# Graph attention and a two-of-eight expert layer: four statistics moved from the first choice to the second

**Trace summary.** The page is one execution under the profiler, slowest core; times in us unless marked ns, Lnnn a source line. Parts: engine busy times, 40 slices in busy tenths (PEclk is TensorE's granted clock), DMA queues, the critical chain, the costliest instruction groups (busy, mean ns, idle before and its releaser), DMA issues.

```text
span 502.3 us, 12145 instructions
## 1 busy us (share of the span) xinstructions
PE 329.2 (66%) x3468; PEld 301.3 (60%) x3468; DVE 433.6 (86%) x1346; ACT 321.5 (64%) x729; POOL 300.5 (60%) x286
## 2 busy tenths in 40 slices
PE   1665849494847556341029999999999999992000
PEld 1464839393746545230018999999999999991000
DVE  5788899999998989998808999999999899993995
ACT  3688687878787938016927776777777677671500
POOL 2000047677777777776722778787787877777500
PEclk9988978787979797755559999999999999997555
DMA  7507354951414111111724556776444444515599
GB/s 216 168 20 275 109 201 126 161 167 49 136 39 136 39 53 38 48 53 43 136 44 71 104 99 102 112 102 104 102 98 86 88 88 95 83 50 212 193 348 304
DMA packets 101299, 59.00 MB, mean 117 GB/s; under 512 B 63803, under 2 KB 92384, under 8 KB 100724
## 3 DMA queue, kind: packets, MB, share of 16 engines
q1 hardware_dynamic: 83856, 36.63, 30.9%
q0 software_dynamic: 8640, 16.87, 11.9%
q10 hardware_dynamic: 8740, 4.72, 3.1%
HBM read 25.85 MB, written 23.94 MB: 99 GB/s over the span
## 4 chain that ended last, share of the span: by engine, by line
POOL 32%; PE 20%; issue 19%; DVE 16%; ACT 8%; DMA 3%; POOLq 1%; SPq 0%; DVEq 0%; ACTq 0%
POOL expert_out L401 22%; POOL expert_rows L389 10%; DVE X L1140 6%; PE bank L637 5%; PE bank L628 4%; ACT S L443 4%; PE bank L612 3%; PE bank L619 3%; PE bank L653 2%; DVE S L846 2%; ACT S L450 1%; PE bank L646 1%; DMA wf<-expert_out 1%; DVE stats L804 1%; ACT xn L421 1%
## 5 line engine op out<-in xcount | busy, mean ns | idle before, releaser
L401 POOL DMA_INDIRECT expert_out<-y_sb,tag x142 | 158.0, 1113 | 60.8 <-issue 43.0
L564 ACT ACTIVATE S<-bank,b1T,inv 128x256 f32<-128x256 f32 x284 | 137.0, 563 | 61.0 <-PE bank L736 60.5
L389 POOL DMA_INDIRECT expert_rows<-pack_even,target_even x64 | 69.5, 1086 | 85.7 <-DVE target_even L935 67.1
L750 PE MATMUL bank<-w2h,adj_sb 128*128 x568 | 100.1, 219 | 1.7 <-DVE hl L1115 1.6
L752 PE MATMUL bank<-w2h,hl 128*128 x568 | 99.8, 219 | 0.0
L751 PE MATMUL bank<-w2l,adj_sb 128*128 x568 | 99.8, 219 | 0.0
L734 PE MATMUL bank<-xT,w1h 128*128 128x256 f16 x284 | 78.1, 275 | 30.4 <-DMA xT<-expert_rows 30.4
L1115 DVE SCALAR_TENSOR_TENSOR hl<-S,scale,adj_sb 128x1024 f16<-128x1024 f32 x71 | 91.2, 1284 | 2.5
L389 POOL DMA_INDIRECT expert_rows<-pack_odd,target_odd x64 | 69.3, 1082 | 26.2 <-issue 21.0
L1113 DVE TENSOR_SCALAR adj_sb<-S,scale 128x1024 f16<-128x1024 f32 x71 | 62.2, 876 | 18.8 <-ACT S L564 16.8
L735 PE MATMUL bank<-xT,w1h 128*128 128x256 f16 x284 | 78.1, 275 | 0.0
(11 more groups left out here) (169 smaller groups left out, 673.8 us busy)
## 6 DMA issues: line engine op xcount, KB each, us to landing
adj_sb<-in_adj_dram SPq DMA_DIRECT2D x8, 1024.0 KB, 6.1
X<-in_x_dram SPq DMA_DIRECT2D x8, 512.0 KB
wf<-expert_out SPq DMA_DIRECT2D x4, 1024.0 KB, 8.9
out_dram<-X ACTq DMA_DIRECT2D x16, 256.0 KB, 4.5
expert_out<-y_sb,tag POOLq DMA_INDIRECT x142
wf<-in_L_ffn_W_dram SPq DMA_DIRECT2D x1, 2048.0 KB, 11.7
xT<-expert_rows SPq DMA_TRANSPOSE x71
tag<-expert_rows SPq DMA_DIRECT2D x71, 1.0 KB
```

The costliest lines, as they stand in the source:

```text
L389: pool.indirect_dma_start(rows_d[:, :], bass.IndirectOffsetOnAxis(ap=targets[b % 2][:, c, t:t + 1], axis=0), packs[b % 2][:, c, t, :], Non ...
L401: pool.indirect_dma_start(y_d[:, :], bass.IndirectOffsetOnAxis(ap=tag[:, s % TS, half, :].bitcast(U32), axis=0), y_sb[:, s % YR, half * P: ...
L564: ins = act.activation(hid[:, k, c * T:(c + 1) * T], Z[k][c // 2][:, (c % 2) * T:(c % 2 + 1) * T], ACT.Gelu, bias=b1T[:, bass.ds(e * C + c ...
L750: pe.matmul(y, hh[:, u % 4, at], hi, start=(c == 0), stop=False)
```

**Old kernel.**

| what | value |
|---|---|
| median of three executions | 505.55 us |
| the profiled execution's own time | 503.99 us |
| its span | 502.3 us |
| mean granted TensorE clock | 0.841 |
| VectorE (DVE) busy | 433.6 us, 86% |
| TensorE (PE) busy | 329.2 us, 66% |
| ScalarE (ACT) busy | 321.5 us, 64% |
| GpSimd (POOL) busy | 300.5 us, 60% |
| GpSimd idle before the even scatters of rows (L389), of it on VectorE's targets (L935) | 85.7 us, 67.1 us |

**Reference program.**

```python
# x: (32, 256, 128) f32, adj: (32, 256, 256) int32
x = x + gnn(layernorm(x), adj, W, a)       # masked attention over each graph's 256 nodes
x = x + ffn(layernorm(x), Wg, bg, W1, b1, W2, b2)

def ffn(x, ...):
    gate_logits = xf @ Wg + bg             # 8 experts
    top_w, top_i = top_k(gate_logits, 2)   # the two choices
    top_w = softmax(top_w)
    for e in range(8):
        h = gelu(xf @ W1[e] + b1[e])       # 128 -> 512
        out = out + w_dense[:, e:e + 1] * (h @ W2[e] + b2[e])
```

**Patch.** The four statistics of tiles 0 to 3 of batch i + 2 leave the front of `first_choice` and go between the first four steps of `second_choice`. Those of tiles 4 to 7 stay between the steps of the first choice. The wait for the load of X (`s_x`) stays where it was.

```diff
                 if b is not None:
                     dve.wait_ge(s_x, b * 16 + 16)
                     dve.sem_inc(s_vturn, 1)
-                    for t in range(4):
-                        dve.bn_stats(stats[:, 0, t, :], X[:, bass.ds(b * BT + t, 1), :])
                 dve.wait_ge(s_lg, l + 1)
...
-            def second_choice(l):
+            def second_choice(l, b=None):
                 rout(dve.scalar_tensor_tensor(lg[:, :, :], oh1[:, :, :], REJECT, lg[:, :, :], ALU.mult, ALU.add))
-                choose(oh2, m2, f2, None, 0)
+                choose(oh2, m2, f2, b, 0)
...
                 if l is not None:
                     first_choice(l, i + 2 if more else None)
-                    second_choice(l)
+                    second_choice(l, i + 2 if more else None)
```

**Estimate beforehand.** The prediction took VectorE to set the pace where the change acts: emptying the front gains about zero, and the second choice's longer steps add 4 x 0.25 = 1.0 us to 505.55 us, giving 506.5 us, range 505.4 to 507.3.

**Effect.** Change in run time: +0.74%.

| | before | after |
|---|---|---|
| median, executions beside each other | 506.22 us (504.77 to 507.19, 6) | 510.20 us (509.88 to 511.21, 6) |
| the profiled execution's own time | 503.99 us | 509.94 us |
| its span | 502.3 us | 508.2 us |
| mean granted TensorE clock | 0.841 | 0.830 |

The change makes the kernel slower: ratio 1.0074, 95% interval 1.0048 to 1.0100, or 3.7 us, with 2.4 to 5.1 us in the interval. The two traces differ by more, 5.9 us, because the profiled execution of before was a quick one, 503.99 us; of 28 later executions of that kernel none was as quick (median 506.31 us, from 504.28 to 508.51).

What follows compares the result with a forecast made beforehand.

Steps and rivals of the forecast that it cites:

- The front gave nothing back: Ahead of the bias add (L898): taking 0.86 us of statistics away only lengthens the wait for the logits, gain about zero.
- The four steps grow by about 0.25 us a round: In the second choice: a statistic beside each of four steps lengthens them by about 0.23 to 0.27 us in sum.
- The sum, 4 x 0.25 us and nothing else: Over four batches: the longer steps pass to the end without slack, +1.0 us on 505.55 us, about 506.5 us.
- VectorE idle for under 1 us in a round: In a steady batch: VectorE sets the pace, with about 24.2 us of it and under 1 us idle.
- The way named for the other side: Gate matmuls come earlier beside idle VectorE: 0.86 less 0.25 us, four times, 2.4 us, 503.1 us; faster by over 0.2%: 0.06.

**Why the prediction was right about the direction and wrong about the size.**

**The front gave nothing back: right.** The forecast held that the four statistics ahead of the logits stood in the shadow of TensorE's gate matmuls, so that taking 0.86 us away would only lengthen VectorE's wait. The add starts 0.03 to 0.04 us behind the last gate matmul before and after. With the front emptied and nothing added the kernel took 507.4 us beside 506.3 us, ratio 1.0023 with 1 inside the interval; with the front kept and the second choice filled it was as slow as after the change, 509.9 us. It holds for the clock that these kernels had: with spare matmuls that kept the clock up, the add waited for the statistics, 0.22 us behind the last gate matmul in the third round, and with the front emptied the stretches ahead of the second to fourth round's add were 0.10 to 0.18 us shorter.

**The four steps grow by about 0.25 us a round: right.** The forecast read 0.23 to 0.27 us from the first choice's filled steps against the second's unfilled ones. From the bias add to the row maxima the four rounds grew from 8.38, 8.39, 8.44 and 8.39 us to 8.65, 8.67, 8.81 and 8.68 us, 1.21 us in all where 1.0 was said.

**The sum, 4 x 0.25 us and nothing else, hence 506.5 us: wrong, and this is the step that failed.** It took every other stretch of a round to be of fixed length, which put the clock's share at nothing. Measured is +3.7 us (2.4 to 5.1). The main cause of what goes beyond the steps is TensorE's clock: with spare matmuls that hold the clock up in both kernels the change costs 1.3 us instead of 3.7. (The forecast also had VectorE idle for under 1 us in a round; in the trace of before it is busy for 88.8 us of the four rounds' 96.9 us, so 2.0 us a round are without an operation. The longer steps passed on in full all the same.)

From the second round on TensorE pauses for about 7.2 us in each until ScalarE's first probabilities, its clock falls from 2.4 to 1.2 GHz meanwhile, and it rises again some time after the matmuls have begun again. Where the rise falls, ahead of the norm's last operation (shift) or behind it, sets how soon the next logits are there. The timeline of the kernel before, ahead of the fifth round's logits:
```profile
145.02 2.10 PE L628 MATMUL bank<-ident,S 128*128 128x128 f32 x8 [7.24 <-ACT S L450]
...
148.70 0.18 DVE L827 SCALAR_TENSOR_TENSOR shift<-mv,rstd 128x16 f32<-128x16 f32 x1
148.81 1.06 PE L637 MATMUL bank<-h_sb,pT 128*128 128x128 f32 x8
...
155.12 0.23 DVE L898 TENSOR_TENSOR lg<-bank,bg_rep 128x64 f32<-128x64 f32 x1 [0.71 <-PE bank L653]
```
and of the kernel after:
```profile
148.51 2.10 PE L628 MATMUL bank<-ident,S 128*128 128x128 f32 x8 [7.22 <-ACT S L450]
...
152.19 0.18 DVE L827 SCALAR_TENSOR_TENSOR shift<-mv,rstd 128x16 f32<-128x16 f32 x1
153.03 1.80 PE L637 MATMUL bank<-h_sb,pT 128*128 128x128 f32 x8
...
154.88 0.61 DVE L868 SCALAR_TENSOR_TENSOR X<-bank,rsum,X 128x128 f32<-128x128 f32 x2 [0.38 <-PE bank L637]
...
160.10 0.22 DVE L896 TENSOR_TENSOR lg<-bank,bg_rep 128x64 f32<-128x64 f32 x1 [1.01 <-PE bank L653]
```
The same eight attention matmuls behind the shift (L637) take 1.06 us and 1.80 us, and the way from shift to add 6.42 us and 7.91 us. The clock over the 2 us behind the shift (stretches; busy time of PE, PEld, DVE, ACT and POOL, granted clock, DMA share, GB/s), ahead of the fourth and fifth round's logits, before:
```profile
124.64:126.64 2.00, 2.00 (x20) 1.83 (x18) 1.71 (x8) 1.27 (x5) 1.70 (x2) 1.00 0.20 66
148.70:150.70 2.00, 2.00 (x19) 1.76 (x18) 1.71 (x8) 1.35 (x5) 1.70 (x2) 1.00 0.20 66
```
and after:
```profile
127.88:129.88 2.00, 2.00 (x19) 1.80 (x18) 1.71 (x8) 1.31 (x5) 1.70 (x2) 1.00 0.20 66
152.19:154.19 2.00, 2.00 (x11) 2.00 (x11) 1.71 (x8) 1.11 (x4) 1.70 (x2) 0.50 0.20 66
```
In the last of them TensorE is at 0.50 throughout and gets 11 matmuls done instead of 19. All five rounds, named by the logits that the stretch leads to, with the moment of the clock's rise worked out from the mean clock of stretches of 0.4 us:

| round | before: rise against shift | shift to next add | after: rise against shift | shift to next add |
|---|---|---|---|---|
| 2 | +0.6 us | 7.04 us | +2.3 us | 7.85 us |
| 3 | -0.1 | 6.70 | +0.5 | 7.00 |
| 4 | -0.5 | 6.50 | -0.6 | 6.47 |
| 5 | -0.7 | 6.42 | +2.4 | 7.91 |
| 6 (unchanged code) | +0.1 | 7.13 | +1.7 | 7.92 |

The Trainium skill, "TensorE: Matmul & The Clock Gate", section "Part 1: The HAM clock gate", says that an idle TensorE goes to 1.2 GHz and that the moment of its return is set by a count that runs freely and doesn't restart with the kernel. The table agrees as far as it goes: the return lies at no fixed distance from the kernel's own work.

**Levelling the clock.** With spare matmuls in that pause, shift to add is 6.2 to 6.4 us in every one of the five rounds, with and without the change, and the change costs 1.2 us by the medians (502.30 and 503.49 us) instead of 4.0 us (506.22 and 510.20 us). By the ratios 1.3 of the 3.7 us are left and about 2.4 us go through the clock, with about 2 us either way from the intervals: more than zero, but its size is only roughly known. A plain operation of 0.26 us ahead of the same steps, without a statistic, cost 2.3 us (ratio 1.0045, 1.0018 to 1.0072). That points to the delay and not to the statistics as such, but its interval holds the bare delay of 1.04 us too.

**The way named for the other side, the logits coming earlier over an idle VectorE, did not happen.** From the second round on the gate matmuls took 2.07 to 2.08 us, beside the statistics and beside an idle VectorE alike, and with the front emptied alone the stretches from shift to add were 1.94 us longer in sum, not shorter. With the clock held up the emptied front gave back the 0.10 to 0.18 us a round told above, far from 0.86 us.

**What stays open.** The size of the clock's share in any one execution is in part luck. Of the traces' 5.9 us, 1.23 us lie ahead of the first changed round's logits, and the trace of the kernel with the front emptied alone had 1.94 of the 3.36 us from shift to add without a longer step. The traces suggest why the longer round fares worse on average. In each of the six traces without spare matmuls the clock's rises behind TensorE's pause came 23.9 or 27.3 us after one another in the first six rounds, and where it was 27.3 us, the stretch from shift to the next add took 7.55 to 8.01 us. The changed rounds last 24.0 us at their shortest before and 24.4 us after, from add to add, so after the change the rise comes earlier in each round than in the one before it by more, until the next one is late: at 79.5, 103.4, 127.3, 154.6 and 178.5 us, against 76.3, 100.2, 124.1, 148.0 and 171.9 us before. Late rises were two of five in the kernel after and two in the kernel with the front kept and the second choice filled, one each with two statistics moved, with the plain delay and with the front emptied alone, and none in the kernel before. That is one execution of each kernel, and the one with the front emptied had its late rise behind a round of 24.0 us; so the rule isn't shown. Moving two statistics instead of four gave 1.0028 (0.9996 to 1.0060), too wide to tell proportion from a threshold.

**What to carry to other kernels.**

A wait that hides work is free room, and work taken out of it is paid wherever it goes: first look at what the engine waits for behind the work that is to move, and how short the margin is (here 0.86 us of statistics inside a wait for matmuls). In a pipeline in which TensorE pauses in every round, add to the direct cost of a delay what the granted clock can take, by comparing the same stretch in rounds with an early and with a late rise (here 6.4 and 7.9 us), and widen the range by that. When two kernels are compared, level the clock in both with spare matmuls once: it tells roughly what of a difference goes through the clock. And don't size a change from one trace of each kernel: here a single pair differed by 5.9 us where the kernels differ by 3.7.

**What the runs showed of the hardware.**

Keeping TensorE busy in its pause was worth as much as the change lost, 0.74% each: the kernel before with 18 to 28 spare matmuls a round took 502.30 us, ratio 0.9926 (0.9901 to 0.9951), with a mean clock of 0.886 in its trace instead of 0.841.

A wait on the end of the last operation costs VectorE a visible stretch. Timeline of the kernel before, three operations on 64 elements per partition, the second without a wait for the first, the third behind a wait for the second:
```profile
114.48 0.23 DVE L921 TENSOR_TENSOR oh<-oh,slot 128x64 f32<-128x64 f32 x1
114.63 0.22 DVE L922 TENSOR_TENSOR oh<-oh,slot 128x64 f32<-128x64 f32 x1
114.88 0.22 DVE L923 TENSOR_REDUCE target_f<-oh 128x8 f32<-128x64 f32 x1
```
From start to start it is 0.15 us without a wait and 0.25 us with one. A statistic placed into a step with such a wait adds about 0.07 us (0.33 us from start to start instead of 0.26), against 0.2 us (1.64 us for eight) in a row of its own; that it uses the gap is our reading of these numbers. The Trainium skill, "VectorE: DVE Perf Modes", section "The DRAIN you can't avoid", holds that a semaphore after each operation costs nothing over one after the last; in this case, with operations this short, the measurement differs and decides.
